# A sandwich transformer block on eight cores: load order at the start, VectorE's order in each attention step, the last pair's remainders, and fewer filler products

### What is the reference?

```python
x = x + LN(attention_block(LN(x)))       # LN: (x - mean) / sqrt(var + eps), over 128
x = x + LN(ternary_ffn(LN(x)))
# attention_block: q, k, v = three own layer norms of x, each @ W (128 x 1024) + b; 16 heads of 64
#   p = softmax(q k^T / sqrt(128) + mask);  h = (p v) @ Wo + bo + x
#   return gelu(LN(h) @ W1 + b1) @ W2 + b2 + h
# ternary_ffn: silu(x w1) * (x w2), gelu(. h1), gelu(. h2), . w3, with weights of -1, 0, 1
```

### What does the change do?

Seven things:
1. Loads: both halves of x come on SyncE's queue, one behind the other; `ident` becomes ScalarE's first load, ahead of `vec`.
2. VectorE's order in a step: value remainders (of the step before), maxima 0, query remainders, maxima 1, key remainders, ffn reductions, shift rows, then attention out and normalise. In step 0 the key remainders of pair 2 come behind the shift rows.
3. Remainders of pair 7 by heads: GpSimd has head 0 of both halves, VectorE head 1 of both; VectorE also makes the high part of half 1, head 1 (`last_hi`), which ScalarE did. The wait ahead of `values(7, 0)` now takes in VectorE's part.
4. Turned outputs of pairs 5, 6 and 7 are scaled by ScalarE, behind all its work of the loop; the load of the Gelu table comes behind the first of them.
5. The projection of pair 5 moves from the end of step 7 to step 8.
6. Six filler transposes ahead of `values(7, 1)` go.
7. Fillers in the norms: 13 become 10, 24 become 20.

```diff
-START_PRODUCTS, FIRST_PRODUCTS, FILL_PRODUCTS, NORM_PRODUCTS, TWO_NORMS_PRODUCTS = 12, 2, 6, 13, 24
+START_PRODUCTS, FIRST_PRODUCTS, FILL_PRODUCTS, NORM_PRODUCTS, TWO_NORMS_PRODUCTS = 12, 2, 6, 10, 20
-PROJECTED = {6: ((0, 1, 2, 3), ()), 7: ((4,), (5,)), 8: ((), (6,))}
+PROJECTED = {6: ((0, 1, 2, 3), ()), 7: ((4,), ()), 8: ((5,), (6,))}
+
+SCALED_LATE = PAIRS - 3
...
-                sp.dma_start(x[:, 0:QT, :], a["x"][:, 0:QT, :]).then_inc(x_in[0], 16)
+                for part in range(2):
+                    half_x = slice(part * QT, part * QT + QT)
+                    sp.dma_start(x[:, half_x, :], a["x"][:, half_x, :]).then_inc(x_in[part], 16)
...
-                    if (j, c) == (LAST, 1):
-                        pe.wait_ge(s["plo_made"], 4 * j + 3)
-                        pe.wait_ge(s["plo_last"], 1)
+                    if j == LAST:
+                        pe.wait_ge(s["plo_made"], 4 * j + c + 1)
+                        pe.wait_ge(s["plo_last"], c + 1)
...
-                    if i == PAIRS:
-                        turn_identity(FILL_PRODUCTS, QB)
...
-                act.dma_start(x[:, QT:KT, :], a["x"][:, QT:KT, :]).then_inc(x_in[1], 16)
+                act.dma_start(ident[:], a["ident"]).then_inc(s["ident_in"], 16)
                 act.dma_start(vec[:], a["vec"]).then_inc(s["vec_in"], 16)
-                act.dma_start(ident[:], a["ident"]).then_inc(s["ident_in"], 16)
...
-                    for h in ((A_B[:1], A_B[1:]) if (j, c) == (LAST, 1) else (A_B,)):
-                        h = slice(h[0], h[-1] + 1)
-                        act.activation(phi[j % 2][:, c, h, :], p32[:, c, h, :], ACT.Copy).then_inc(s["phi_made"], 1)
+                    h = slice(0, 1 if (j, c) == (LAST, 1) else 2)
+                    act.activation(phi[j % 2][:, c, h, :], p32[:, c, h, :], ACT.Copy).then_inc(s["phi_made"], 1)
...
-                act.wait_ge(s["half_set"], 1)
-                act.activation(warm[:], half[:], ACT.Gelu_apprx_tanh)
+                for j in range(SCALED_LATE, PAIRS):
+                    act.wait_ge(s["att_turned"], j + 1)
+                    act.activation(attT[:, j, :], ps[:, TURNED, 0:OWN_TOKENS], ACT.Identity, bias=col("bv", j), scale=v_scales[:, 1:2])\
+                       .then_inc(s["att_made"], 1)
+                    if j == SCALED_LATE:
+                        act.wait_ge(s["half_set"], 1)
+                        act.activation(warm[:], half[:], ACT.Gelu_apprx_tanh)
...
-                            if (j, c, h) != (LAST, 1, 1):
+                            if (j, h) != (LAST, 1):
                                 p_lo(j, c, h)
...
+                def last_hi():
+                    dve.wait_ge(s["pv_out"], 2 * (LAST - 2) + 2)
+                    dve.wait_ge(s["exp_made"], 4 * PAIRS)
+                    dve.tensor_copy(phi[LAST % 2][:, 1, 1, :], p32[:, 1, 1, :]).then_inc(s["phi_last"], 1)
+
+                def last_lo(c):
+                    dve.wait_ge(s["pv_out"], 2 * (LAST - 2) + c + 1)
+                    if c:
+                        dve.wait_ge(s["phi_last"], 1)
+                    else:
+                        dve.wait_ge(s["phi_made"], 2 * LAST + 1)
+                    dve.tensor_tensor(plo[LAST % 2][:, c, 1, :], p32[:, c, 1, :], phi[LAST % 2][:, c, 1, :], ALU.subtract)\
                        .then_inc(s["plo_last"], 1)
...
                 for i in STEPS:
+                    if i >= 2:
+                        for n in V_IN_STEP[i - 1]:
+                            values_lo(n)
                     if is_pair(i + 1):
                         maxima(i + 1, 0)
                     if i == 0:
                         values_lo(1)
+                    elif is_pair(i + 1):
+                        queries_lo(i + 1)
+                    if is_pair(i + 1):
+                        maxima(i + 1, 1)
+                    if is_pair(i + 2) and i:
+                        keys_lo(i + 2)
                     for g in LOW_IN_STEP[i]:
                         low_bits_of(g)
                     if is_pair(i + 1):
-                        maxima(i + 1, 1)
+                        shift_rows(i + 1)
                     if i == 0:
                         keys_lo(2)
-                    if is_pair(i + 1):
-                        shift_rows(i + 1)
-                    if is_pair(i + 2) and i:
-                        keys_lo(i + 2)
+                        for n in V_IN_STEP[0]:
+                            values_lo(n)
+                    if i == LAST:
+                        last_lo(0)
                     if i == PAIRS:
-                        last_lo()
-                    if is_pair(i - 2):
+                        last_hi()
+                        last_lo(1)
+                    if 0 <= i - 2 < SCALED_LATE:
                         attention_out(i - 2)
                     if is_pair(i - 1):
                         normalise(i - 1)
-                    for n in V_IN_STEP[i]:
-                        values_lo(n)
-                    if is_pair(i + 2):
-                        queries_lo(i + 2)
-                attention_out(PAIRS - 1)
```

More of the change, by code:

```diff
@@ L170, in build @@
                  "v_out v_hi v_lo k_out q_out k1_made q1_made k2_made q2_made "
-                 "sc_out max_made max_turned shift_made st_out exp_made phi_made plo_made plo_last pv_out recip_made norm_made att_turned att_made "
+                 "sc_out max_made max_turned shift_made st_out exp_made phi_made plo_made phi_last plo_last pv_out recip_made norm_made att_turned att_made "
                  "ffn_rounded xb_made steps pool_steps h_out hb2_made y_made y_turned yT_made m1_out m1_made m2_out "
@@ L597, in phi_part @@
                         act.wait_ge(s["pv_out"], 2 * (j - 2) + c + 1)
-                    act.wait_ge(s["exp_made"], 4 * j + 2 * c + 2)
-                    for h in ((A_B[:1], A_B[1:]) if (j, c) == (LAST, 1) else (A_B,)):
-                        h = slice(h[0], h[-1] + 1)
-                        act.activation(phi[j % 2][:, c, h, :], p32[:, c, h, :], ACT.Copy).then_inc(s["phi_made"], 1)
+                    act.wait_ge(s["exp_made"], 4 * j + 2 * c + (1 if (j, c) == (LAST, 1) else 2))
+                    h = slice(0, 1 if (j, c) == (LAST, 1) else 2)
+                    act.activation(phi[j % 2][:, c, h, :], p32[:, c, h, :], ACT.Copy).then_inc(s["phi_made"], 1)
                 def values_hi(n):
@@ L862, in values_lo @@
                                              v_scales[:, 0:1], at[:, :, 0:HD], ALU.mult, ALU.subtract).then_inc(s["v_lo"], 1)
-                def last_lo():
-                    dve.wait_ge(s["phi_made"], 2 * PAIRS + 1)
-                    dve.tensor_tensor(plo[LAST % 2][:, 1, 1, :], p32[:, 1, 1, :], phi[LAST % 2][:, 1, 1, :], ALU.subtract)\
+                def last_hi():
[9 more added lines that the diff above has]
+                    dve.tensor_tensor(plo[LAST % 2][:, c, 1, :], p32[:, c, 1, :], phi[LAST % 2][:, c, 1, :], ALU.subtract)\
                        .then_inc(s["plo_last"], 1)
```

### Where does the old version spend its time?

The page is one execution under the profiler, slowest core; times in us unless marked ns, Lnnn a source line. Parts: engine busy times, 40 slices in busy tenths (PEclk is TensorE's granted clock), DMA queues, the critical chain, the costliest instruction groups (busy, mean ns, idle before and its releaser), DMA issues.

```text
span 114.4 us, 2559 instructions; the slowest of 8 cores (111.1 to 114.4 us)
## 1 busy us (share of the span) xinstructions
PE 96.9 (85%) x993; PEld 73.4 (64%) x993; DVE 76.6 (67%) x167; ACT 63.7 (56%) x105; POOL 54.3 (47%) x63
## 2 busy tenths in 40 slices
PE   4924988897999998998998998979799998999600
PEld 2304743573869776796777997879467467899500
DVE  2450668976848759687598978357588826876750
ACT  0403455669889897677876847793018017455000
POOL 3160019234693997738478498891020312544220
PEclk9996569999999999999999999999999999999955
DMA  2984099999980000000000000000000000000001
GB/s 45 259 216 157 2 303 251 285 344 418 428 329 11 9 0 0 6 0 0 6 0 0 0 6 3 6 0 6 0 0 0 0 0 0 0 6 0 9 8 44
DMA packets 3638, 9.02 MB, mean 79 GB/s; under 512 B 670, under 2 KB 2216, under 8 KB 3624
## 3 DMA queue, kind: packets, MB, share of 16 engines
q1 hardware_dynamic: 2880, 8.52, 22.7%
q10 hardware_dynamic: 744, 0.30, 1.0%
HBM read 5.81 MB, written 0.13 MB: 52 GB/s over the span
## 4 chain that ended last, share of the span: by engine, by line
PE 50%; DVE 23%; DMA 7%; issue 6%; ACT 5%; POOL 3%; ACTq 1%; POOLq 1%; DVEq 0%
DMA ident<-in_ident 7%; PE ps L402 7%; DVE negp L829 6%; PE ps L335 6%; PE ps L284 5%; PE ps L501 4%; PE ps L302 4%; DVE val L861 4%; PE ps L246 3%; DVE k L816 3%; PE ps L386 3%; PE ps L253 2%; PE ps L415 2%; POOL plo L741 2%; DVE attT L854 2%
## 5 line engine op out<-in xcount | busy, mean ns | idle before, releaser
L741 POOL TENSOR_TENSOR plo<-p,phi 128x512 f16<-128x512 f32 x31 | 35.4, 1162 | 17.7 <-ACT phi L601 17.7
L592 ACT ACTIVATE p<-ps 128x512 f32<-128x512 f32 x32 | 17.4, 595 | 9.7 <-PE ps L340 5.8
L829 DVE TENSOR_REDUCE negp<-ps 128x2 f32<-128x1024 f32 x16 | 19.4, 1221 | 3.0 <-PE ps L302 2.7
L601 ACT ACTIVATE phi<-p 128x1024 f16<-128x1024 f32 (+1 forms) x17 | 17.0, 1008 | 0.8
L335 PE MATMUL ps<-q,k 64*128 64x256 f32 x192 | 15.1, 279 | 0.0
L335 PEld LDWEIGHTS ps<-q,k 64*128 64x128 f32 x192 | 14.3, 186 | 0.7
L363 PE MATMUL ps<-val,phi 128*128 128x65 f16 x128 | 13.4, 193 | 0.6 <-POOL plo L741 0.6
L365 PE MATMUL ps<-val,phi 128*128 128x64 f16 x128 | 13.3, 194 | 0.0
L366 PE MATMUL ps<-val,plo 128*128 128x65 f16 x128 | 13.3, 192 | 0.0
L363 PEld LDWEIGHTS ps<-val,phi 128*128 128x128 f16 x128 | 11.7, 96 | 1.8 <-issue 0.8
L365 PEld LDWEIGHTS ps<-val,phi 128*128 128x128 f16 x128 | 11.8, 97 | 0.1
(11 more groups left out here) (146 smaller groups left out, 203.1 us busy)
## 6 DMA issues: line engine op xcount, KB each, us to landing
wf<-in_wf SPq DMA_DIRECT2D x3, 768.0 KB, 8.7
wfr<-wf SPq DMA_DIRECT2D x3, 768.0 KB, 10.5
wv<-in_wv SPq DMA_DIRECT2D x1, 512.0 KB, 8.2
wf<-in_wf SPq DMA_DIRECT2D x1, 512.0 KB, 12.0
wo<-in_wo SPq DMA_DIRECT2D x1, 512.0 KB, 11.3
wfr<-wf SPq DMA_DIRECT2D x1, 512.0 KB, 10.5
wqk<-in_wk SPq DMA_DIRECT2D x2, 192.0 KB, 8.3
wqk<-in_wq SPq DMA_DIRECT2D x2, 192.0 KB, 8.3
```

The costliest lines, as they stand in the source:

```text
L592: act.activation(p32[:, c, h, :], ps[:, st_bank("s", n), :], ACT.Exp, scale=1.0 / ROOT)\
L601: act.activation(phi[j % 2][:, c, h, :], p32[:, c, h, :], ACT.Copy).then_inc(s["phi_made"], 1)
L741: pool.tensor_tensor(plo[j % 2][:, c, h, :], p32[:, c, h, :], phi[j % 2][:, c, h, :], ALU.subtract)\
L829: dve.tensor_reduce(negp[:].rearrange("p (h w) -> p h w", h=2)[:, :, t], ps[:, bank:bank + 2, :], AX, ALU.max, negate=True).then_inc(s["ma ...
```

### How fast was the old version?

| | us |
|---|---|
| median of 3 runs | 116.58 (115.33 to 117.37) |
| the profiled execution | 116.2 |
| its span, slowest core (core 6) | 114.4 |
| spans of the cores | 111.1 to 114.4 |

### What was expected?

The late `ident` load delayed the slowest core's head, while TensorE was nearly always busy in the steps. Gains 4.4 + 0.1 + 0.2 + 1.1 = 5.8 us off 116.2 gave 110.4 profiled, 110.8 median; range 109.0 to 113.4.

### Did it help?

The edit saved 4.6% of the run time.

The changed kernel takes 111.36 us (median of 10 runs, 109.90 to 116.57), the kernel before 116.97 (median of 10, 115.33 to 118.22). The ratio is 0.954, with a 95% interval of 0.946 to 0.961: 4.6% faster. The ratio leaves out slower runs such as the one of 116.57, in which the four cores of one die show a granted clock of 0.83 to 0.93, while medians and ranges here take in every run. Forecast were 110.8 us and 109.0 to 113.4. The profiled execution took 110.21 us; its slowest core is now core 7.

What follows compares the result with a forecast made beforehand.

Steps and rivals of the forecast that it cites:

- Head, 4.4: Start to first score products: with `ident` early, `wv` becomes the late load and scores start at 11.8, not 16.19; 4.4 us gained.
- the sentence that set aside the clock: Head: against a low clock, core 4 kept its clock over 1.65 us of idleness and the new gaps are shorter.
- first rival: Head stays slow: lower clock or late `fixed_in`, scores at 13 to 13.5, perhaps low clock behind them; 112.5 us, chance 0.2.
- From these products to the end every core takes the same: From first score products to the end: 98.2 us on core 6, 98.3 on core 4, so head gains reach the end.
- VectorE's order, 0.1: Steps: 1.4 us of waits for first maxima go, less 0.65, 0.6 and about 0.05 lost; 0.1 us gained.
- rival of a free order: Steps and last pair: reductions and shared remainders find cover, total gain 7.4 us, time 109.2; chance 0.14.
- Last pair, 0.2: Pair 7's remainders shared by heads: `values(7, 1)` gains between 0.1 and 0.5 us, taken as 0.2.
- Norms, 1.1: Fewer fillers in the two norms: 0.3 us gained in the first, 0.85 in the second, together 1.1.
- the rival on the slower side: Norms: the clock falls while TensorE idles up to 0.4 us, doubling fillers and ffn products; 119 us, chance 0.05.
- End, 0: From TensorE's last product to the end: no term was forecast, so a change of 0.

Runs made afterwards that it cites:

- fillers ahead of the bound: Changed kernel with four more filler products of 512 columns between pair 0's keys and TensorE's wait for the bound: 111.55 us (1 run).
- the change again: The changed kernel unedited, as a control on the same chip: 111.03 us (6 runs), ratio 0.951 to the kernel before.

### Why was the prediction right, and where it was not?

The sign, the median (110.8 against 111.36) and the profiled time (110.4 against 110.21) were right, and so was the main mechanism, the head. That the total came out so close is in part luck: a loss of 1.56 us and a gain of 1.54, both forecast at 0, cancel. Step by step:

- *Head, 4.4: right in size and place.* Waits went from `ident` to `wv`, the reduction started at 9.90 and the scores at 11.81, as worked out. What failed is the sentence that set aside the clock: that core 4 kept it over 1.65 us of idleness and the new gaps are shorter. On core 7 it fell after 1.22 us. The kernel before already spoke against that sentence: of its eight cores only core 4 kept the full clock up to the scores, and core 5 fell with 2.26 us of idleness. The second half of the first rival came true without the first: the low clock over the products behind the scores, at 1.56 us, but no late scores. "From these products to the end every core takes the same" doesn't hold once one core falls behind them. The gain also needed the second half of x off ScalarE's queue, which the forecast costed at 0.
- *VectorE's order, 0.1: the mis-sized term.* It is 0.64 with step 0. The waits saved were put at 1.4 by their row, but steps 2 to 4 shortened by 0.27, 0.49 and 0.49 and step 5's saving is worth another 0.45 (its -0.08 and the 0.53 that it lost): 1.7 in all. The run with the reductions between the maxima gives 1.56 for the same, with 0.9 for what they cost. Why the steps gain more than the row's 1.4 is not shown. The losses were put at 0.6 and 0.65 and are 0.53 and 0.47: the reductions cost 0.59 each up to the shift rather than 0.64, and start 0.09 before the maxima end. The two waits stand where forecast. The rival of a free order is out: the reductions cost 0.9.
- *Last pair, 0.2: right (0.16), with little from the sharing.* As worked out, the engines' operations on SBUF wait for each other, and the normalising sets `values(7, 0)`. VectorE's last remainder ends 7.40 us behind pair 7's first products (74.60 against 67.20), before 7.56 (78.22 against 70.66). But that shows only because the six transposes are gone: with them back the stretch is 11.0, where before it was 10.98. The Trainium skill's page "SBUF — State Buffer", section "Who interferes with whom", makes the port pair that VectorE and GpSimd share an exclusive lock. The trace agrees for the copy too: 1.34 us of GpSimd beside it, against 1.16 alone.
- *Norms, 1.1: 0.92.* The first norm gave 0.16 and not 0.3. The forecast let the transposes follow at `z`'s end at no cost, but with ten fillers the second transpose waits for the second half of `z`: they are done 0.37 us behind its end (81.05 against 80.68). The second norm gave 0.76 of 0.85 (5.29 + 0.23 before, 4.42 + 0.34 after). No clock fell in the norms, the rival on the slower side.
- *End, 0: missed.* 1.54 us came from a store that no longer shares its time with a block of instructions. The forecast put no term on what follows TensorE's last product; the row of 3.2 beside the 1.7 of its twin on the other queue stood among the transfers of the kernel before. The Trainium skill's page "Runtime: NRT & Kernel Launch", section "Instruction fetch mechanics", says that instructions come in blocks of 16 KiB and that the cost of crossing into a new one is mostly hidden. Here the tenth block is not hidden: the store beside it takes twice as long. The measurement decides.

What stays open: why one core's clock falls behind 1.2 us of idleness while another's holds over 2.7. Which engine's instructions the tenth block holds the transfer rows don't say; thirteen more products of TensorE bring it back where seven did not, so its program is the likeliest, but that is argued. In the profiled executions with the changed kernel's loads and the bound ahead of the scores, one to three cores of eight fall, and the slowest of them sets the time. On six of the thirteen that fell, the adding to `w_top` had been held by GpSimd's subtraction, for 0.65 to 1.0 us, a collision that no core of the kernel before has and for which the forecast has no term.

### What carries over to other kernels?

Look at the last transfer as at any other: if one of two equal stores takes twice as long, see what else is on the queues, for a few instructions fewer can take it away (and a few more can bring it). A wait for a load in front of a sparsely busy TensorE costs twice where the clock falls behind it, and moving the waiting product behind other work helped here where four fillers did not. When an order of instructions is changed, cost each piece by its start-to-start distance up to the instruction that others wait for, since waits and durations in their rows differ from it by a tenth or more.

### What did the runs show of the hardware that was not expected?

- A 16 KB block of instructions on the stores: 3.0 to 4.2 us for a 64 KB store against 1.6 to 1.7, on 15 of 16 core profiles with ten blocks; with nine, 1.6 to 1.8 on every core of every kernel.
- The granted clock fell to its lower level behind idle pieces of 1.22, 1.86 and 2.73 us (the changed kernel, fillers ahead of the bound, the change again), and held over 1.86, 2.37 and 2.73 on other cores of the last two: the length of one idle piece did not tell which.
- A copy from float32 to float16 on VectorE (0.42 us) holds up a GpSimd subtraction as a two-input one does, and GpSimd's holds VectorE's: 1.46 us for what takes 0.69.
- It holds the smallest one too: adding one column to another, 0.16 us, took 0.81 to 1.25 us on the nine core profiles in which it started beside GpSimd's subtraction, and ended with that one each time, within 0.02 us.
